# A graph network with two expert layers: the second expert layer's slots split into first and second choices, and the routing redone in batches

**Trace summary.** How to read it: one execution, slowest core, us unless ns; L and a number is a source line. 1 busy time by engine, 2 the same in 40 slices (tenths; PEclk the granted TensorE clock), 3 DMA queues, 4 the chain that set the end, 5 groups by cost and what they waited for, 6 DMA issues and landing times.

```text
span 3851.8 us, 47837 instructions
## 1 busy us (share of the span) xinstructions
PE 2927.3 (76%) x12463; PEld 2041.4 (53%) x12463; DVE 2458.3 (64%) x6668; ACT 1186.6 (31%) x3129; POOL 2174.9 (56%) x2118
## 2 busy tenths in 40 slices
PE   5666655677777778998899177777777776798997
PEld 4333344555556646665788034444445444565654
DVE  5688888887777758665422566666666665633332
ACT  5443344566666625343011201111111111022221
POOL 1676555677777760000244077777777775555554
PEclk9897877899999979999799579888877887899999
DMA  5333222233333331222344534444444445433332
GB/s 162 100 102 87 78 68 70 80 85 89 89 88 88 90 100 66 105 104 93 98 151 125 162 108 119 119 116 119 119 116 119 119 116 92 142 57 53 55 54 42
DMA packets 185287, 379.99 MB, mean 99 GB/s; under 512 B 38765, under 2 KB 109719, under 8 KB 184632
## 3 DMA queue, kind: packets, MB, share of 16 engines
q0 software_dynamic: 118128, 285.10, 29.2%
q1 hardware_dynamic: 57960, 82.67, 6.1%
q10 hardware_dynamic: 8928, 9.04, 0.8%
HBM read 301.11 MB, written 77.44 MB: 98 GB/s over the span
## 4 chain that ended last, share of the span: by engine, by line
PE 47%; DVE 17%; DMA 16%; issue 14%; POOL 3%; ACT 2%; DVEq 1%; SPq 0%; POOLq 0%
PE bank L767 18%; DMA out_rows<-normed,item_weight 8%; DMA ring_or_weights<-gather_table,item_other_node 6%; PE bank L1612 5%; PE bank L1428 4%; DVE acc_or_weights L734 4%; PE bank L963 4%; PE bank L1229 4%; PE bank L1032 3%; POOL ring_or_weights L778 2%; PE bank L1443 2%; PE bank L1818 2%; DVE normed L719 1%; DVE acc_or_weights L879 1%; ACT normed L949 1%
## 5 line engine op out<-in xcount | busy, mean ns | idle before, releaser
L778 POOL DMA_INDIRECT ring_or_weights<-gather_table,item_other_node x1660 | 1655.1, 997 | 705.8 <-issue 369.1
L734 DVE TENSOR_TENSOR acc_or_weights<-bank,acc_or_weights 128x257 f32 (+1 forms) x1660 | 702.9, 423 | 540.6 <-PE bank L767 438.7
L767 PE MATMUL bank<-ring_or_weights 128*128 128x256 f32 x1660 | 637.2, 494 | 264.5 <-DVE acc_or_weights L734 87.0
L767 PE MATMUL bank<-ring_or_weights,normed 128*128 128x257 f32 x1660 | 571.1, 438 | 266.6 <-issue 170.6
L767 PEld LDWEIGHTS bank<-ring_or_weights 128*128 128x128 f32 x1660 | 321.1, 229 | 539.4 <-issue 272.6
L767 PEld LDWEIGHTS bank<-ring_or_weights,normed 128*128 128x128 f32 x1660 | 297.3, 210 | 459.0 <-issue 403.6
L1032 PE MATMUL bank<-acc_or_weights,normed 128*98 128x256 f32 x782 | 262.1, 419 | 124.9 <-ACT acc_or_weights L1020 119.7
L949 ACT ACTIVATE normed<-normed,edge_records_by_src 128x64 f32<-128x64 f32 x896 | 236.0, 340 | 358.5 <-DVE normed L924 357.4
L1229 PE MATMUL bank<-identity,normed 128*128 128x128 f32 x1764 | 267.2, 284 | 99.3 <-DVE normed L573 46.3
L1229 PEld LDWEIGHTS bank<-identity,normed 128*128 128x128 f32 x1764 | 214.0, 147 | 181.4 <-issue 83.2
L1563 POOL DMA_INDIRECT normed<-hidden_rows,item_weight x56 | 53.6, 958 | 451.6 <-DVE item_weight L1516 433.0
(11 more groups left out here) (339 smaller groups left out, 4045.3 us busy)
## 6 DMA issues: line engine op xcount, KB each, us to landing
ring_or_weights<-gather_table,item_other_node POOLq DMA_INDIRECT x1660, 2.8
hidden_rows<-normed SPq DMA_DIRECT2D x49, 512.0 KB, 2.6
acc_or_weights<-in_L_ffn_Wd SPq DMA_DIRECT2D x8, 1024.0 KB, 5.4
acc_or_weights<-in_L_ffn_W SPq DMA_DIRECT2D x16, 512.0 KB, 9.7
gather_table<-normed SPq DMA_DIRECT2D x7, 896.0 KB, 4.1
gather_table<-acc_or_weights SPq DMA_DIRECT2D x7, 896.0 KB, 4.0
gather_table<-normed SPq DMA_DIRECT2D x24, 258.0 KB, 3.5
out_rows<-x_rows SPq DMA_DIRECT2D x24, 256.0 KB
```

Of the source, the lines that this page charges most:

```text
L734: v.tensor_tensor(into, bank[i % nbank][:, 0:width], into, ALU.add).then_inc(added, 1)
L767: m.matmul(bank[i % nbank][:, 0:width], lhsT=hot, rhs=ring[:, i % RING, 0:width], start=True, stop=True).then_inc(sum_made, 1)
L778: g.indirect_dma_start(ring[:, i % RING, 0:D], None, table, IndirectOffsetOnAxis(ap=gidx[:, i:i + 1], axis=0)).then_inc(ring_in[i % RING], 16)
```

**Timings so far.**

- three runs: 3852.34, 3853.91, 3855.11 us, median 3853.91
- profiled execution: 3853.61 us, span of its trace 3851.8 us
- TensorE busy: 2927.3 us (76%), mean granted clock 0.884 of full
- VectorE busy: 2458.3 us (64%)
- GpSimd busy: 2174.9 us (56%)
- ScalarE busy: 1186.6 us (31%)

**Computes.**

```python
gate_logits = x_flat @ Wg + bg + bias
topk_vals, topk_idx = jax.lax.top_k(gate_logits, 2)
topk_w = jax.nn.softmax(topk_vals, axis=-1)
combine = (jax.nn.one_hot(topk_idx, 8) * topk_w[..., None]).sum(axis=1)
h = relu(einsum('td,edh->teh', x_flat, W1) + b1)      # 256 -> 512
y = einsum('teh,ehd->ted', h, W2) + b2                # 512 -> 256
out = einsum('ted,te->td', y, combine)
```

**Modification.**

- `choose0_vector` finds the largest probability of all 49 tiles and its place with operations over all of them (392 numbers a partition).
- Routing handles 49 columns at a time. Counts and positions come from operations 392 wide (8 experts by 49 columns); one-hots are made for 8 columns in one operation (`RB`), of slots 56 wide and of lanes 128 wide; the row's number now multiplies the slots' one. TensorE multiplies two columns at a time (112 by 256), into `bank[7]`, and `route_copy` and `route_turn` add the two halves and turn them. POOL makes no one-hots.
- The second layer has 112 slots: 56 for the first choices, 56 for the second. Only the first choices are routed ahead of the slots. The second choices' routing (`l == 2`) is spread over slots 2 to 31, in DVE's program behind a slot's line 1944, in TensorE's behind the turn of the next slot's rows.
- Scatters within a half do not wait for each other; the first of the second half waits for all before it. `ys1`'s four buffers have a semaphore each. `xg` has six buffers; a gather stands behind the scatter and waits for `f_out`. A lane's gate is column `D` or `D + 1` of the gathered row, by the half, so `is_first`, `is_second` and `slot_gate` are gone.
- The weights are loaded in 16 parts of 512 KB (`load_part`): three at the start of `second_sync`, twelve in it, after pairs 2, 4, ... 24, as the sums in their space have been used, and one after the last.

```diff
 SLOTS0 = (T * P + E0 * (P - 1)) // P
-SLOTS1 = (2 * T * P + E1 * (P - 1)) // P
+SLOTS1 = 2 * SLOTS0
+RB = 8
+RBATCHES = -(-T // RB)
...
-    NX = 5
+    NX = 6
...
-        for t in range(T - 1):
...
-        v.tensor_copy(gate[:, 0:T], best[:, :, 0])
-        vs.then(v.tensor_copy(chosen[:, 0:T], best_at[:, :, 0]))
+        v.tensor_scalar(r_run, iota[:, 0:8], -8.0, None, ALU.add)
+        vs.then(v.tensor_reduce(gate[:, 0:T], probs, AX.X, ALU.max))
+        vs.then(v.tensor_tensor(eq, probs, gate[:, 0:T].unsqueeze(2).broadcast_to([P, T, 8]), ALU.is_equal))
+        vs.then(v.tensor_tensor(eq, eq, r_run.unsqueeze(1).broadcast_to([P, T, 8]), ALU.mult))
+        vs.then(v.tensor_reduce(chosen[:, 0:T], eq, AX.X, ALU.min))
+        vs.then(v.tensor_scalar(chosen[:, 0:T], chosen[:, 0:T], 8.0, None, ALU.add))
...
+    def by_expert(a):
+        return a.rearrange("p (e t) -> p e t", e=8)
+    def route_counts(l):
+        who = chosen[:, T:2 * T] if l == 2 else chosen[:, 0:T]
+        vs.then(v.tensor_tensor(by_expert(r_in), who.unsqueeze(1).broadcast_to([P, 8, T]),
+                                iota[:, 0:8].unsqueeze(2).broadcast_to([P, 8, T]), ALU.is_equal))
+        v.tensor_reduce(r_cnt, by_expert(r_in), AX.X, ALU.add).then_inc(r_counted, 1)
+        vs.then(v.tensor_tensor_scan(r_at, r_in, r_in, 0.0, ALU.add, ALU.max))
+        v.wait_ge(r_counted, l + 1)
+        vs.then(v.tensor_tensor_scan(r_run, r_cnt, r_cnt, 0.0, ALU.add, ALU.max))
+        vs.then(v.tensor_tensor(r_run, r_run, r_cnt, ALU.subtract))
+    def route_count_sums(l):
+        m.wait_ge(r_counted, l + 1)
+        m.matmul(bank[7][:, 0:8], lhsT=ones[:, :], rhs=r_cnt, start=True, stop=True)
+        m.matmul(bank[7][:, 8:16], lhsT=tri[:, :], rhs=r_cnt, start=True, stop=True).then_inc(r_summed, 1)
+    def route_places(l):
         v.wait_ge(r_summed, l + 1)
+        vs.then(v.tensor_scalar(r_int, bank[7][:, 0:8], float(P - 1), None, ALU.add))
...
+        vs.then(v.tensor_tensor(r_off, r_off, bank[7][:, 8:16], ALU.add))
+        vs.then(v.tensor_tensor(r_off, r_off, r_run, ALU.subtract))
+        vs.then(v.tensor_tensor(by_expert(r_at), by_expert(r_at), r_off.unsqueeze(2).broadcast_to([P, 8, T]), ALU.add))
+        vs.then(v.tensor_tensor(r_at, r_at, r_in, ALU.mult))
+        vs.then(v.tensor_reduce(r_pos, r_at.rearrange("p (e t) -> p t e", e=8), AX.X, ALU.add))
+        whole = pos[:, 0:T]
+        vs.then(v.tensor_copy(whole, r_pos))
         vs.then(v.tensor_scalar(whole, whole, 7, None, ALU.arith_shift_right))
+        vs.then(v.tensor_copy(r_slot, whole))
+        v.scalar_tensor_tensor(r_lane, r_slot, -float(P), r_pos, ALU.mult, ALU.add).then_inc(r_ready, 1)
         v.wait_ge(r_ready, l + 1)
+    def route_hots(l, b):
+        q = l * RBATCHES + b
+        c = slice(b * RB, min(T, b * RB + RB))
+        n = c.stop - c.start
+        if q >= 2:
+            v.wait_ge(r_used, q - 1)
+        lo, hi = lo_hots[:, q % 2, 0:n, :], hi_hots[:, q % 2, 0:n, :]
+        if n % 2:
+            v.memset(hi_hots[:, q % 2, n:n + 1, :], 0.0)
+        vs.then(v.tensor_tensor(hi, iota[:, 0:SLOTS0].unsqueeze(1).broadcast_to([P, n, SLOTS0]),
+                                r_slot[:, c].unsqueeze(2).broadcast_to([P, n, SLOTS0]), ALU.is_equal))
+        v.tensor_tensor(lo, iota[:, :].unsqueeze(1).broadcast_to([P, n, P]),
+                        r_lane[:, c].unsqueeze(2).broadcast_to([P, n, P]), ALU.is_equal)
+        v.tensor_tensor(hi, hi, row_id[:, c].unsqueeze(2).broadcast_to([P, n, SLOTS0]), ALU.mult).then_inc(r_hots, 1)
+    def route_sums(l, b):
+        q = l * RBATCHES + b
+        n = min(RB, T - b * RB)
+        m.wait_ge(r_hots, q + 1)
+        for c in range(0, n, 2):
+            last = m.matmul(bank[7][0:2 * SLOTS0, 16:16 + 2 * P],
+                            lhsT=hi_hots[:, q % 2, c:c + 2, :].rearrange("p c k -> p (c k)"),
+                            rhs=lo_hots[:, q % 2, c:c + 2, :].rearrange("p c k -> p (c k)"),
+                            start=b == 0 and c == 0, stop=b == RBATCHES - 1 and c + 2 >= n)
+        last.then_inc(r_used, 1)
+    def route_copy(l):
+        v.wait_ge(r_used, (l + 1) * RBATCHES)
+        v.tensor_copy(r_parts[0:2 * SLOTS0], bank[7][0:2 * SLOTS0, 16:16 + 2 * P]).then_inc(r_copied, 1)
+    def route_turn(l):
+        m.wait_ge(r_copied, l + 1)
+        for k in range(2):
+            last = m.matmul(bank[7][:, 272:272 + SLOTS0], lhsT=r_parts[0:2 * SLOTS0, k * P:(k + 1) * P],
+                            rhs=ident[0:2 * SLOTS0, k * SLOTS0:(k + 1) * SLOTS0], start=k == 0, stop=k == 1)
+        last.then_inc(r_turned, 1)
...
+    def route_rows(l):
+        to = slice(SLOTS0, SLOTS1) if l == 2 else slice(0, SLOTS0)
+        v.wait_ge(r_turned, l + 1)
+        vs.then(v.tensor_copy(r_got, bank[7][:, 272:272 + SLOTS0]))
+        vs.then(v.tensor_scalar(r_empty, r_got, 0.0, beyond, ALU.is_equal, ALU.mult))
+        vs.then(v.tensor_scalar(r_got, r_got, -1.0, 0.0, ALU.add, ALU.max))
+        v.tensor_copy(from_row[:, to], r_got).then_inc(routed, 1)
+        v.tensor_tensor(to_row[:, to], r_got, r_empty, ALU.add).then_inc(routed, 1)
         v.wait_ge(routed, 2 * l + 2)
...
+    def route_vector(l, row):
+        route_counts(l)
+        route_places(l)
+        for b in range(RBATCHES):
+            route_hots(l, b)
+        route_experts(l, row)
+        route_copy(l)
+        route_rows(l)
+    def route_tensor(l):
+        route_count_sums(l)
+        for b in range(RBATCHES):
+            route_sums(l, b)
+        route_turn(l)
...
+    def sums_under(k):
+        return min(HEADS, -(-(k + 1) * PART // (G2 * AW))) if k * PART < (T + 1) * AW else 0
+    def load_part(k):
+        y.wait_ge(a_tr, sums_under(k))
+        part = view(C, 4 * k * PART, PART)
+        if k < E1:
+            y.dma_start(part.rearrange("p (k n) -> p k n", k=KD),
+                        f1_w1[k].rearrange("(k p) n -> p k n", p=P)).then_inc(ew_in, 16)
+        else:
+            y.dma_start(part.rearrange("p (k n) -> p k n", k=KH1),
+                        f1_w2[k - E1].rearrange("(k p) n -> p k n", p=P)).then_inc(ew_in, 16)
     def second_sync(when):
+        for k in range(2 * E1):
+            if sums_under(k) == 0:
+                load_part(k)
         for gi in range(HEADS):
             a, n = pairs[gi]
+            for k in range(2 * E1):
+                if sums_under(k) == gi and gi:
+                    load_part(k)
...
         y.wait_ge(added, ITEMS + ITEMS)
-        for e in range(E1):
-            y.dma_start(w1e[:, e * KD * HID1:(e + 1) * KD * HID1].rearrange("p (k n) -> p k n", k=KD),
-                        f1_w1[e].rearrange("(k p) n -> p k n", p=P)).then_inc(ew_in, 16)
-            y.dma_start(w2e[:, e * KH1 * D:(e + 1) * KH1 * D].rearrange("p (k n) -> p k n", k=KH1),
-                        f1_w2[e].rearrange("(k p) n -> p k n", p=P)).then_inc(ew_in, 16)
+        for k in range(2 * E1):
+            if sums_under(k) == HEADS:
+                load_part(k)
         y.dma_start(b1e, f1_b1.rearrange("e h -> (e h)").partition_broadcast(P)).then_inc(ew_in, 16)
         y.dma_start(b2e, f1_b2.rearrange("e d -> (e d)").partition_broadcast(P)).then_inc(ew_in, 16)
...
                 if u >= 4:
-                    v.wait_ge(rows_added, 16 * (u - 3))
+                    v.wait_ge(rows_added[u % 4], 16 * (u // 4))
                 v.tensor_tensor(ys1[:, u % 4, :], bank[5 + u % 2][:, 0:D],
                                 b2e[:, ds(regs[u // 4][u % 4] // KH1, D)], ALU.add).then_inc(e_y, 1)
-            if i < SLOTS1:
-                v.wait_ge(gate_taken, 2 * i + 1)
-                v.scalar_tensor_tensor(slot_gate[:, i % 2, 0:1], xg[:, i % NX, D:D + 1], is_first[:, i:i + 1],
-                                       slot_gate[:, i % 2, 1:2], ALU.mult, ALU.add).then_inc(gate_taken, 1)
+            second_choices_vector(i)
             if u >= 0:
                 v.wait_ge(e_y, SLOTS0 + u + 1)
-                v.wait_ge(gate_taken, 2 * u + 2)
-                v.tensor_scalar(ys1[:, u % 4, :], ys1[:, u % 4, :], slot_gate[:, u % 2, 0:1], None,
+                v.wait_ge(ring_in[u % NX], 16 * (ring_loads(2, u % NX) + u // NX + 1))
+                choice = D + u // SLOTS0
+                v.tensor_scalar(ys1[:, u % 4, :], ys1[:, u % 4, :], xg[:, u % NX, choice:choice + 1], None,
                                 ALU.mult).then_inc(f_out, 1)
-    ON_GPSIMD = [c for c in range(2 * T) if c % 5 in (0, 2, 4)]
...
+    def second_choices_vector(i):
+        if i == 2:
+            route_counts(2)
+        if i == 4:
+            route_places(2)
+        if i >= 6 and i % 3 == 0 and (i - 6) // 3 < RBATCHES:
+            route_hots(2, (i - 6) // 3)
+        if i == 28:
+            route_experts(2, KD * HID1)
+        if i == 29:
+            route_copy(2)
+        if i == 31:
+            route_rows(2)
+    def second_choices_tensor(i):
+        if i == 3:
+            route_count_sums(2)
+        if i >= 8 and i % 3 == 2 and (i - 8) // 3 < RBATCHES:
```

(57 more changed lines are left out.)

99 lines of the change are left out of this document (26 added, 73 removed).

**Effect.** New time over old: 0.9819, so faster.

The changed kernel took 3782.83 us (median of six runs, 3780.75 to 3788.78) against 3854.39 (six runs, 3847.31 to 3857.48): ratio 0.9819, 95% interval 0.9806 to 0.9832. That is 71.6 us less; 64.6 were forecast, and 3789 lies 6 us over the median. The profiled execution took 3785.16, its span is 3783.4.

The account below looks back on a forecast made before the run. In the slots, waiting for each scatter's landing held TensorE's 4.10 us to 4.69, and routing stood alone ahead. Gains 15.4 + 28.2 + 21.0 = 64.6 off 3853.61 gave 3789.0 us, range 3772 to 3812.

Parts of the forecast that it names:

- Scatter pace: Slots: waiting for each scatter's landing holds a slot to 4.69 us; without it TensorE goes at 4.10.
- The rival that landings do not overlap: Slots: landings queue one after another, the 4.69 us pace stays, 53.8 over the forecast, 3843; chance 0.10.
- Routing: Choice and routing ahead of the slots: gain 15.4 us in layer 0 and 28.2 in layer 1.
- The half clock in the first batches: New routing: 2.0 us added for TensorE's first batches at half clock, giving 28.1 per route.
- The rival of half clock throughout: Both routes: TensorE's 3.45 us sets each batch, not DVE's 2.36; +5.4 per route, 3800; chance 0.12.
- The rival that it saves nothing: One-hots: a column still costs 0.42 us, hots 20.6 not 15.1, total 3803; chance 0.03.
- Second choices beside the slots: Slots: the second choices' routing adds 12.6 us of TensorE sums and 5.0 of DVE stalls to 446.9.
- The hots: Slots: second choices' one-hot batches fit DVE's idle time, 0.4 us taken; without that cover seven batches cost 16.
- the three waits: Slots, TensorE waiting for DVE: 1.8 us for count sums, 1.9 after places, 0.9 between copy and turn.
- Weights: Loading 15 of 16 parts in the second aggregation: cost 0 (bounds −2 to 10), gain 0 in the route.
- their rival: Second aggregation: weight loads hold the gathers, 12×9.9 = 119 us longer, 3908; chance 0.04.
- The end of the slots: From the last h matmul to the span's end: 26.1 us before, 19.1 after, by removing 6.95 of scatters' lag.

Follow-up runs that it names:

- the held scatters: The changed kernel, but each scatter again waits until the one before has landed: 3839.06 us, ratio 0.9966 against the kernel before.
- two in flight: The changed kernel, but each scatter waits, within a half, until the last but one has landed: one run, 3780.62 us.
- added matmuls: The changed kernel with 24 more 128-column matmuls into an unused bank after the count sums of the two routes ahead of slots: 3779.64 us, ratio 0.9809.

**Why the prediction was right, point by point.**

- **Scatter pace.** Right, as the held scatters show. GpSimd's wait for landings went from 122.2 us to 1.7; the scatter of slot 56, where the halves meet (3554.03), waits no longer than its neighbours, 1.24 us. The rival that landings do not overlap fell: two in flight already cover them.
- **Routing.** 16.2 and 28.7 for 15.4 and 28.2. The half clock in the first batches was there at about the size taken (waits of 1.28 and 1.52 for 2.0); where added matmuls kept the clock full, the waits were gone. The Trainium skill, "TensorE: Matmul & The Clock Gate", section on the HAM clock gate, has activity release the slow level; the run with added matmuls agrees (1.00 for 0.87 in layer 0). The rival of half clock throughout fell: from the third batch on the changed kernel's sums take 1.98.
- **Batching.** The rival that it saves nothing fell: 0.42 a column alone, 16.0/49 = 0.33 batched. The tier table of "VectorE: DVE Perf Modes" in the Trainium skill, which by its rates puts the pair ahead, is outweighed here by the cost of each instruction (0.16 us by the estimate above).
- **Second choices beside the slots.** 463.2 us for the 109 periods (3306.62 to 3769.83), forecast 446.9 + 12.6 + 5.0 = 464.5. The hots were covered (0.4 taken); the three waits stood where the prediction had put them, 1.51, 1.81 and 0.77 for 1.8, 1.9 and 0.9.
- **Weights.** No cost and no gain, as taken; their rival fell.
- **The end of the slots** was mis-sized: 19.1 taken, 13.6 measured. I removed the scatters' lag and kept the 10.4 from the last scatter's start to the span's end as a constant. It fell to 5.0, because GpSimd's drain took 1.79 us instead of 7.34, which nothing in the prediction foresaw: of the 7.4 by which the slots did better, 5.5 are this. The total was right with this term wrong because the range had room for it.

The last rows of the changed kernel's timeline, answering to the earlier trace rows:

```profile
3769.83 1.88 PE L2073 MATMUL bank<-acc_or_weights,normed 128*128 x4
...
3777.29 0.35 DVE L2009 TENSOR_SCALAR normed<-normed 128x256 f32<-128x256 f32 x1
3778.42 1.53 POOL L2115 DMA_INDIRECT out_rows<-normed,item_weight  x1 [1.66 <-DMA out_rows<-normed,item_weight]
```

**What to carry to other kernels.**

A wait for the landing of one's own last transfer is a pace: compare the landing with the period of the bound engine, and split the work so that transfers in flight cannot meet; two in flight were enough. Work put beside a full engine is not free: here 16 us beside the slots, against 22 ahead of them. Of the 16, 12 are TensorE's own part, and 4 are waits for pieces of VectorE's work that are longer than its idle time; those can be cut smaller. Many short operations are paid per instruction, so batch them over a broadcast axis; and look at the clock of the engine that waits for the batches. When a list of waits names an engine that was long done, look for the instruction that ended last.

**What was not expected of the hardware.**

- The end of the span after the last scatter, 10.4 or 5.0 us by the program: GpSimd's drain took 7.34 us in the four runs of the one and 1.79 in the ten of the other.
- The clock fell again while TensorE waited 4.25 us for the first gather: the first h took 3.57 though the sums before it had full clock (in the run with added matmuls; granted 0.77 in the wait, 3285.90 to 3290.10, and 0.50 in the transposes behind it, 3290.10 to 3291.70).
- The same work up to the first choice of expert ended up to 7 us apart, by 1818 to 1825 us, in executions of kernels whose programs do that work alike: with 7 us in a sum of 65, a forecast is better read by stages than by the total.
